# Local scores of 64 columns without a mask product, softmax sums by VectorE, and a one-instruction change per head, in a recurrent memory layer

## What was changed

The score product of each segment now goes to 64 columns, two segments of a pair one above the other in partitions (`near`, 128x4x64), and the mask product is gone. VectorE adds the mask as it takes the scores out of PSUM, reduces the maximum, and subtracts it; ScalarE takes one exponential of 128x256 in place; VectorE reduces the sums, inverts them and multiplies them by a 0/1 tile `own`, so that GpSimd's product by `prec` writes the 128x128 blocks with zeros off the diagonal. In VectorE's order the sums now come before the two `add_read` instead of behind them. The change `delta` is now formed with its sign turned, in one instruction per head in place of two per pair of heads, and the update subtracts.

```diff
--- before.py
+++ after.py
@@ -1205,8 +1205,8 @@
         wo = t.sb("m_wo", [P, NJ, HID])
         share = t.sb("m_share", [P, 2, NGRP * GH])
         se = t.sb("m_se", [P, NGRP * GH])
-        ident_b = t.sb("m_ident_b", [P, P], BF16)
-        mask_b = t.sb("m_mask_b", [P, P], BF16)
+        mask = t.sb("m_mask", [P, SEG])
+        own = t.sb("m_own", [P, 2])
         xT = [t.sb(f"m_xT{n}", [P, 2, KC, S], F32R) for n in range(PAR)]
         qT = t.sb("m_qT", [P, S])
         kT = t.sb("m_kT", [P, S])
@@ -1218,9 +1218,10 @@
         v = [t.sb(f"m_v{g}", [P, NPAIR, GH, DK]) for g in range(2)]
         am = [t.sb(f"m_am{g}", [P, NPAIR, GH, DK]) for g in range(2)]
         at = [t.sb(f"m_at{n}", [P, GH, S]) for n in range(NAT)]
+        near = t.sb("m_near", [P, NPAIR, SEG])
         pr = t.sb("m_pr", [P, NPAIR, P])
         prT = t.sb("m_prT", [P, S])
-        negm, psum_, prec = t.sb("m_negm", [P, NPAIR]), t.sb("m_psum", [P, NPAIR]), t.sb("m_prec", [P, NPAIR])
+        rowmax, psum_, prec = t.sb("m_rowmax", [P, NPAIR]), t.sb("m_psum", [P, NPAIR]), t.sb("m_prec", [P, NPAIR, 2])
         mem = t.sb("m_mem", [P, GH, WB])
         rd = t.sb("m_rd", [P, GH])
         xn, y, g2 = (t.sb("m_" + n, [P, NBLK * HID]) for n in ("xn", "y", "g2"))
@@ -1246,9 +1247,10 @@
         v_psum, v_ready, kn_psum, kn_ready = (t.sem(n) for n in ("v_psum1", "v_ready1", "kn_psum", "kn_ready"))
         sc_ready, max_raw, max_ready, p_ready, rs_ready, pn_ready = (
             t.sem(n) for n in ("sc_ready", "max_raw", "max_ready", "p_ready", "rs_ready", "pn_ready"))
+        sc_taken, sum_ready = t.sem("sc_taken"), t.sem("sum_ready")
         pt_psum, pt_ready, bt_psum, bt_ready = (t.sem(n) for n in ("pt_psum", "pt_ready", "bt_psum", "bt_ready"))
-        d_ready, rd_ready, tmp_ready, delta_ready, read_done, u_ready, mem_ready = (
-            t.sem(n) for n in ("d_ready", "rd_ready", "tmp_ready", "delta_ready", "read_done", "u_ready", "mem_ready"))
+        d_ready, rd_ready, delta_ready, read_done, u_ready, mem_ready = (
+            t.sem(n) for n in ("d_ready", "rd_ready", "delta_ready", "read_done", "u_ready", "mem_ready"))
         am_psum, at_ready, out_psum, acc_ready, stored = (
             t.sem(n) for n in ("am_psum", "at_ready", "out_psum1", "acc_ready", "s_stored"))
         END_BANKS = (5, 4, 0, 1)
@@ -1388,8 +1390,8 @@
 
             def normalise(m, h):
                 pool.wait_ge(rs_ready, m.upto(GH, h + 1))
-                p = pr
-                nc.gpsimd.tensor_tensor(p[:, :, :], p[:, :, :], prec[:, :].unsqueeze(2).broadcast_to([P, NPAIR, P]), ALU.mult).then_inc(pn_ready, 1)
+                nc.gpsimd.tensor_tensor(pr[:, :, :].rearrange("p a (i c) -> p a i c", i=2), near[:, :, :].unsqueeze(2).broadcast_to([P, NPAIR, 2, SEG]),
+                                        prec[:, :, :].unsqueeze(3).broadcast_to([P, NPAIR, 2, SEG]), ALU.mult).then_inc(pn_ready, 1)
 
             def mix(o):
                 pool.wait_ge(rows_in[o.par], 16 * 2 * GH * (o.i // PAR + 1))
@@ -1465,14 +1467,11 @@
 
                 pe.wait_ge(qk_ready, m.upto(2 * GH, 2 * h + 2))
                 if not (m.first and h == 0):
-                    pe.wait_ge(p_ready, m.upto(GH, h))
-                nc.tensor.matmul(ps[:, 6, :].rearrange("p (a c) -> p a c", a=NPAIR), ident_b[:, :],
-                                 mask_b[:, :].unsqueeze(1).broadcast_to([P, NPAIR, P]), start=True, stop=False, skip_group_check=True)
-
+                    pe.wait_ge(sc_taken, m.upto(GH, h))
                 for s in range(NSEG):
                     seg = slice(s * SEG, (s + 1) * SEG)
-                    last = nc.tensor.matmul(ps[khalf(s), 6, seg], qT[:, seg], kT[:, seg],
-                                            start=False, stop=(s >= NSEG - 2), skip_group_check=True)
+                    at_pair = slice(s // 2 * SEG, s // 2 * SEG + SEG)
+                    last = nc.tensor.matmul(ps[khalf(s), 6, at_pair], qT[:, seg], kT[:, seg], start=True, stop=True)
                 last.then_inc(sc_ready, 1)
 
             def turn_probs(m, h):
@@ -1624,10 +1623,7 @@
 
             def probabilities(m, h):
                 act.wait_ge(max_ready, m.upto(GH, h + 1))
-                for p in range(NPAIR):
-                    last = nc.scalar.activation(pr[:, p, :], ps[:, 6, p * P:(p + 1) * P], ACT.Exp,
-                                                bias=negm[:, p:p + 1], scale=float(DK) ** -0.5, accum_out=psum_[:, p:p + 1])
-                last.then_inc(p_ready, 1)
+                nc.scalar.activation(near[:, :, :], near[:, :, :], ACT.Exp, scale=float(DK) ** -0.5).then_inc(p_ready, 1)
 
             def take_turned_probs(m, h):
                 act.wait_ge(pt_psum, m.upto(GH, h + 1))
@@ -1726,13 +1722,23 @@
 
             def maximum(m, h):
                 dve.wait_ge(sc_ready, m.upto(GH, h + 1))
-                nc.vector.tensor_reduce(negm[:, :], ps[:, 6, :].rearrange("p (a c) -> p a c", a=NPAIR), AXX, ALU.max, negate=True).then_inc(max_raw, 1)
+                if h or not m.first:
+                    dve.wait_ge(pn_ready, m.upto(GH, h))
+                nc.vector.tensor_tensor(near[:, :, :], ps[:, 6, 0:NPAIR * SEG].rearrange("p (a c) -> p a c", a=NPAIR),
+                                        mask[:, :].unsqueeze(1).broadcast_to([P, NPAIR, SEG]), ALU.add).then_inc(sc_taken, 1)
+                dve.wait_ge(sc_taken, m.upto(GH, h + 1))
+                nc.vector.tensor_reduce(rowmax[:, :], near[:, :, :], AXX, ALU.max).then_inc(max_raw, 1)
                 dve.wait_ge(max_raw, m.upto(GH, h + 1))
-                nc.vector.tensor_scalar(negm[:, :], negm[:, :], float(DK) ** -0.5, None, ALU.mult).then_inc(max_ready, 1)
+                nc.vector.tensor_tensor(near[:, :, :], near[:, :, :], rowmax[:, :].unsqueeze(2).broadcast_to([P, NPAIR, SEG]), ALU.subtract).then_inc(max_ready, 1)
 
             def inv_sum(m, h):
                 dve.wait_ge(p_ready, m.upto(GH, h + 1))
-                nc.vector.reciprocal(prec[:, :], psum_[:, :]).then_inc(rs_ready, 1)
+                nc.vector.tensor_reduce(psum_[:, :], near[:, :, :], AXX, ALU.add).then_inc(sum_ready, 1)
+                dve.wait_ge(sum_ready, m.upto(2 * GH, 2 * h + 1))
+                nc.vector.reciprocal(psum_[:, :], psum_[:, :]).then_inc(sum_ready, 1)
+                dve.wait_ge(sum_ready, m.upto(2 * GH, 2 * h + 2))
+                nc.vector.tensor_tensor(prec[:, :, :], psum_[:, :].unsqueeze(2).broadcast_to([P, NPAIR, 2]), own[:, :].unsqueeze(1).broadcast_to([P, NPAIR, 2]),
+                                        ALU.mult).then_inc(rs_ready, 1)
 
             def reset_memory(n):
 
@@ -1749,25 +1755,24 @@
                     if s == 0:
                         if p == 0:
                             dve.wait_ge(v_ready, n.upto(NBLK, NBLK))
-                        nc.vector.tensor_copy(delta[0][half, hs, 0:DK], v[n.par][half, 0, hs, :]).then_inc(delta_ready, 1)
+                        nc.vector.tensor_scalar(delta[0][half, hs, 0:DK], v[n.par][half, 0, hs, :], -1.0, None, ALU.mult).then_inc(delta_ready, 1)
                         continue
                     dve.wait_ge(d_ready, n.upto(2 * NREAD, 2 * (s - 1) + p + 1))
                     nc.vector.reciprocal(rd[:, hs], region(DK, WB)[:, hs, 0]).then_inc(rd_ready, 1)
                     if s == NUPD:
                         continue
                     dve.wait_ge(rd_ready, n.upto(2 * NREAD, 2 * (s - 1) + p + 1))
-                    nc.vector.tensor_tensor(delta[s % 2][half, hs, 0:DK], region(0, DK, half)[:, hs, :], rd[half, hs].unsqueeze(2).broadcast_to([SEG, 2, DK]),
-                                            ALU.mult).then_inc(tmp_ready, 1)
-                    dve.wait_ge(tmp_ready, n.upto(2 * (NUPD - 1), 2 * (s - 1) + p + 1))
-                    nc.vector.tensor_tensor(delta[s % 2][half, hs, 0:DK], v[n.par][half, s // 2, hs, :], delta[s % 2][half, hs, 0:DK],
-                                            ALU.subtract).then_inc(delta_ready, 1)
+                    for h in (2 * p, 2 * p + 1):
+                        last = nc.vector.scalar_tensor_tensor(delta[s % 2][half, h, 0:DK], region(0, DK, half)[:, h, :], rd[half, h:h + 1],
+                                                              v[n.par][half, s // 2, h, :], ALU.mult, ALU.subtract)
+                    last.then_inc(delta_ready, 1)
 
             def update(n, s):
                 for p in range(2):
                     hs = slice(2 * p, 2 * p + 2)
                     dve.wait_ge(u_ready, n.upto(2 * NUPD, 2 * s + p + 1))
                     dve.wait_ge(mem_ready, n.upto(2 * NSEG, 2 * s + p + 1))
-                    nc.vector.tensor_tensor(mem[:, hs, :], region(0, WB)[:, hs, :], mem[:, hs, :], ALU.add).then_inc(mem_ready, 1)
+                    nc.vector.tensor_tensor(mem[:, hs, :], mem[:, hs, :], region(0, WB)[:, hs, :], ALU.subtract).then_inc(mem_ready, 1)
 
             def add_read(o, h, bank):
                 dve.wait_ge(am_psum, o.upto(GH, h + 1))
@@ -1897,15 +1902,15 @@
```

(20 more changed lines are left out.)

## The computation

```python
def step(carry, seg):
    mem, z = carry
    qq, kk, vv = seg
    sigma_q = jax.nn.elu(qq) + 1.0
    scores = jnp.einsum('bhsk,bhtk->bhst', qq, kk) / scale
    scores = jnp.where(causal_mask, scores, -jnp.inf)      # 64 x 64, lower triangle
    att_dot = jax.nn.softmax(scores, axis=-1) @ vv
    att_mem = sigma_q @ mem / (sigma_q @ z)
    sigma_k = jax.nn.elu(kk) + 1.0
    delta = vv - sigma_k @ mem / (sigma_k @ z)
    mem_new = mem + jnp.einsum('bhsk,bhsv->bhkv', sigma_k, delta)
    z_new = z + sigma_k.sum(axis=-2, keepdims=True).transpose(0, 1, 3, 2)
    att = beta * att_mem + (1.0 - beta) * att_dot
    out = att.reshape(Bsz, SEG, H * DV) @ Wo
    return ((mem_new, z_new), out)
```

## The kernel as it stood

| | before |
|---|---|
| median of 3 runs | 3029.89 us (3027.91 to 3032.33) |
| profiled execution | 3029.7 us, span 3027.9 us |
| busy share of the span | PE 85%, PEld 62%, DVE 66%, ACT 57%, POOL 27% |
| chain that ended last | PE 37%, DVE 10%, ACT 7%, issue 3% |
| 2000 to 2500 us: busy | PE 483.71, PEld 423.56, DVE 327.61, ACT 305.86, POOL 77.36 us |
| 1600 to 1900 us: busy | PE 277.97, DVE 227.17, ACT 188.71, POOL 47.20 us |
| granted TensorE clock, both stretches | 1.00 |

### Its profile

One profiled execution on the slowest core, in us unless ns is written; L12 is line 12 of the kernel. 1 busy time (PEld: TensorE's weight loads), 2 busy tenths in 40 slices (PEclk: granted clock), 3 DMA queues, 4 the chain that ended last, 5 costly groups with the idle time before them and its releaser, 6 DMA issues.

```text
span 3027.9 us, 50790 instructions
## 1 busy us (share of the span) xinstructions
PE 2586.3 (85%) x17764; PEld 1891.7 (62%) x17764; DVE 1989.8 (66%) x6055; ACT 1713.1 (57%) x3749; POOL 808.7 (27%) x891
## 2 busy tenths in 40 slices
PE   4888499999999345299999899999999999999997
PEld 2444133334333234177787788888888888888886
DVE  3232577777776178868888776666666666666664
ACT  2443377777777122166666666665666666656663
POOL 3666265521212365211111111111111111111111
PEclk9999699999999666599999999999999999999999
DMA  2444455643331454221111211011101011010100
GB/s 83 134 152 133 132 178 189 187 134 109 110 108 45 152 188 161 93 103 57 39 57 60 81 47 39 21 38 55 44 22 38 22 36 66 20 39 20 38 12 10
DMA packets 137544, 246.20 MB, mean 81 GB/s; under 512 B 23504, under 2 KB 96720, under 8 KB 132176
## 3 DMA queue, kind: packets, MB, share of 16 engines
q1 hardware_dynamic: 123344, 215.18, 21.9%
q0 software_dynamic: 13952, 27.82, 3.0%
HBM read 158.42 MB, written 84.49 MB: 80 GB/s over the span
## 4 chain that ended last, share of the span: by engine, by line
PE 37%; DVE 10%; ACT 7%; issue 3%; DMA 0%; POOL 0%; SPq 0%; DVEq 0%; POOLq 0%
PE ps L1439 10%; PE ps L1533 7%; PE ps L1516 6%; PE ps L1493 4%; PE ps L1504 4%; DVE m_delta L1762 3%; DVE m_delta L1759 2%; PE ps L1474 2%; PE ps L1523 2%; DVE m_sk L1725 2%; ACT m_eq L1615 1%; ACT m_kT L1612 1%; PE ps L1461 1%; ACT m_at L1638 1%; ACT m_pr L1628 1%
## 5 line engine op out<-in xcount | busy, mean ns | idle before, releaser
L786 DVE CUSTOM_DVE_ANT_0 a_masked<-ps,a_behind 128x128 bf16<-128x128 f32 (+3 forms) x1024 | 446.8, 488 | 139.6 <-PE ps L672 137.9
L1439 PE MATMUL ps<-m_xT,m_wqk 128*128 128x512 f32 x1536 | 422.2, 411 | 13.0 <-DVE m_mask_b L1934 10.8
L758 ACT ACTIVATE a_p<-ps 128x1024 f32<-128x1024 f32 (+2 forms) x384 | 338.2, 882 | 149.7 <-PE ps L697 147.9
L1392 POOL TENSOR_TENSOR m_pr<-m_pr,m_prec 128x512 f32<-128x512 f32 x128 | 133.3, 1041 | 932.9 <-DVE m_prec L1735 932.9
L1646 ACT ACTIVATE m_am<-ps,m_rd 64x128 f32<-64x128 f32 x896 | 263.2, 357 | 122.3 <-DVE m_rd L1755 119.9
L1516 PE MATMUL ps<-m_delta,m_kn 128*128 128x129 f32 x1792 | 265.6, 284 | 54.8 <-DVE m_delta L1762 36.5
L1439 PEld LDWEIGHTS ps<-m_xT,m_wqk 128*128 128x128 f32 x1536 | 271.5, 190 | 60.5 <-DVE m_mask_b L1934 11.0
L672 PE MATMUL ps<-a_k,a_q 96*128 96x128 bf16 (+3 forms) x1024 | 232.7, 309 | 85.8 <-DVE a_rowmax L786 46.8
L1516 PEld LDWEIGHTS ps<-m_delta,m_kn 128*128 128x128 f32 x1792 | 239.0, 191 | 106.7 <-DVE m_delta L1762 71.4
L1770 DVE TENSOR_TENSOR m_mem<-ps,m_mem 128x258 f32<-128x258 f32 x448 | 187.1, 426 | 149.5 <-PE ps L1516 140.9
L1533 PE MATMUL ps<-m_wo,m_at 128*128 128x256 f32 x1024 | 244.3, 392 | 2.1 <-DVE m_at L1778 2.1
(11 more groups left out here) (248 smaller groups left out, 5018.1 us busy)
## 6 DMA issues: line engine op xcount, KB each, us to landing
m_xT<-xt_dram SPq DMA_DIRECT2D x32, 1024.0 KB, 4.8
parts<-p_part SPq DMA_DIRECT2D x192, 128.0 KB
a_q<-parts SPq DMA_DIRECT2D x64, 192.0 KB
a_k<-parts SPq DMA_DIRECT2D x64, 192.0 KB
values<-p_v SPq DMA_DIRECT2D x16, 544.0 KB, 4.7
a_v<-values SPq DMA_DIRECT2D x64, 136.0 KB
outs<-a_o POOLq DMA_DIRECT2D x256, 34.0 KB
a_q<-parts SPq DMA_DIRECT2D x64, 128.0 KB
```

The source lines that it names most:

```text
L758: nc.scalar.activation(pt[u % 2][:, h0:h0 + n, START[k]:START[k + 1]], src, ACT.Exp, scale=float(HD) ** -0.5).then_inc(exp_done, 1)
L786: last = nc.vector.tensor_tensor_reduce(masked[:, to:to + wide], ps[:, 4 + at % 2, h * wide:(h + 1) * wide], behind[:, S - wide:S], 1.0, - ...
L1439: last = nc.tensor.matmul(ps[:, bank, :], weights, x, start=(c == 0 and n == 0), stop=(c == KC - 1 and n == 2))
```

## A guess before measuring

TensorE was taken to bound the recurrence: 3030 - 28 (mask product) - 23 (half the waits ahead of the write) + 9 (late turning of the probabilities) = 2988 us, range 2966 to 3010.

## Measured

Change in run time: -2.9%.

The kernel after takes 2941.30 us (median of 6 runs, 2939.83 to 2948.89) against 3028.89 us before (3027.91 to 3032.33): a ratio of 0.9713, with an interval of 0.97 to 0.9725. The recurrence's first projection starts at 1288.07 us before and 1288.05 us after, so that all of it lies in the recurrence; a window there went from 52.65 to 49.68 us (2027.63 to 2080.28 before, 2043.80 to 2093.48 after, between two starts of the read-out's turns).

A forecast was written before the change was run, and what follows sets the result against it.

The forecast's parts named there:

- TensorE is the limit, and only its own work and its waits count.: In the recurrence TensorE is busy 483.7 of 500 us, VectorE and ScalarE near two thirds; only TensorE's work and waits count.
- The mask product occupies 0.22 us per head, 28 us in all, and not its listed 379 ns.: Ahead of the scores, dropping the mask product saves 0.22 us for each of 128 heads, 28 us; 379 ns includes pipeline depth.
- One instruction per head saves 0.3 us per pair of heads.: In VectorE's change, two instructions become two independent ones of half the width, 0.6 us together, saving 0.3 us per pair.
- TensorE stands 46 us ahead of the write, and half of it, 23 us, comes back.: At the memory write, TensorE's waits for the change and ScalarE's reads total about 46 us in the recurrence; 23 return.
- The difference costs 0.48 us.: In VectorE's old change, the two instructions per pair of heads take about 0.42 and 0.48 us.
- VectorE gets about as much more work as the change frees.: On VectorE, an added subtract, sum, and product per head take some 1 us, about what the change frees.
- VectorE's longer sums make the turn of the probabilities late, 9 us back.: Sums ahead of GpSimd's product take 0.8 us instead of 0.16; TensorE's turning sometimes waits, 0.07 us per head, 9 us lost.
- ScalarE's shorter exponentials let its memory reads finish earlier.: On ScalarE, four exponentials and four accumulator reads become one instruction, so memory reads finish earlier; counted within the 23 us.
- The strongest way to the other side: Longer chain over sums, GpSimd and turning, plus VectorE's queue: TensorE waits 0.4 us per head, 51 us, 3038 us; slower 0.06.
- The 15 us that its sum takes off: Last term of the slower case's sum for the whole kernel: 3030 - 28 + 51 - 15 = 3038 us.

## Afterwards

### Why the prediction had the cause and half the size

The main cause of the 87.6 us is that VectorE forms the change in one instruction per head. With that alone, put into the kernel before, the time fell from 3030.05 to 2977.14 us, by 53 us; with that alone taken back from the kernel after, it rose from 2941.30 to 3006.38 us, by 65 us. The mask product is the second cause: a product of the same size put back costs 23.5 us (2964.81 us).

Taken off, these 23.5 us leave some 12 of the 35.8 us between the kernel with the change alone (2977.14 us) and the kernel after. The lengths of the windows place them. Behind the part in which VectorE also works on the spline, from about 1820 us on, a window is 52.63 us long before, 51.09 with the change alone, 50.53 in the kernel after with the product put back, and 49.67 after. So the change is worth 1.54 us of a window there, the product 0.86, and 0.56 remain, which is 12 us in the 22 windows of that part. Nearly all of it is the memory reads that ScalarE takes out of PSUM ahead of the write: at the two steps of a window in which it had four exponentials and four accumulator reads to do first, the write still takes 1.16 us of TensorE's chain with the change alone, and 0.89 us after, which is 0.27 us twice. This third part is read from the traces; no run has the wide exponentials as its only difference.

All of the diff but the change gives 24 us (3030.05 to 3006.38 us), no more than the mask product alone. Its windows are 1.24 us shorter than before behind the spline (51.39 us), but 1.0 us longer beside it (56.77 against 55.76 us), where VectorE has the most to do. With the change in one instruction the loss beside the spline is gone (53.93 us), and so the change is worth 65 us on this side and 53 on the other.

- **TensorE is the limit, and only its own work and its waits count.** Right: from 2000 to 2500 us its busy time went from 483.71 to 491.70 us at a granted clock of 1.00, and the time fell though VectorE got no less work.
- **The mask product occupies 0.22 us per head, 28 us in all, and not its listed 379 ns.** Right within 5 us: 0.22 us in the chain, 23.5 us in the time.
- **One instruction per head saves 0.3 us per pair of heads.** The duration was right: two of them take 0.60 to 0.63 us together, where the product took 0.42 and the difference 0.48 us in the mean.
- **TensorE stands 46 us ahead of the write, and half of it, 23 us, comes back.** This step failed, and it is where the forecast lost its size: the change alone gave 53 to 65 us, and ScalarE's earlier reads some 12 us more. The 46 us were the matmuls' idle time, whose ends are modelled, and they show a part of the wait only: from 1350 to 2900 us they name the change with 31.0 us, the weight loads of the same write with 61.5 us. And there was no ground for "half". Where VectorE was really the last, all of the wait came back: in a window behind the spline the eight matmuls of one write, 1.05 us long when nothing holds them up, took 2.08 us at one step (2036.35 to 2038.43 us) and 1.55 us at another, 1.53 us too much together, and with the change alone swapped the window became 1.54 us shorter. The other two waits of a window that the rows put down to the change, 0.37 us each, were not VectorE's. TensorE's load started 0.39 us behind the end of the change and 0.11 us behind the end of a read by ScalarE, and with the change alone swapped the wait stayed, with no named releaser. So the weight loads' waits for the change fell from 61.5 to 2.8 us, but those without a name rose from 24.4 to 44.9 us.
- **The difference costs 0.48 us.** The mean hid a meeting of two engines. Of its 384 instructions 262 met no GpSimd work and took 0.42 us. Another 93 met GpSimd's copy of the key sigmas (0.48 us in the median) and 29, once a window, its second mixing product, where they took 0.99 to 1.00 us, at the very step where TensorE waited longest; in the median both kinds end 0.28 us behind the GpSimd instruction. With the mixing products alone moved some 4.5 us earlier the kernel before took 3018.55 us, 12 us less. The fused instruction reads one tensor from PSUM and one from SBUF, and no one of its 768 took more than 0.36 us, the 244 that met the copy or the mixing products included. The Trainium skill, "SBUF — State Buffer", section "Who interferes with whom", says that a VectorE instruction with two SBUF inputs and a GpSimd instruction that reads SBUF contend for a shared port pair, and one with at most one SBUF input, outside the two-port modes, does not; by that rule the old difference is exposed and the new instruction is not, and the trace agrees on both (997 ns against 360 ns at the longest).
- **VectorE gets about as much more work as the change frees.** Right: 34.5 us of a window before, 34.9 us after.
- **VectorE's longer sums make the turn of the probabilities late, 9 us back.** This did not come: from 1350 to 2900 us the weight loads of the turns wait 0.5 us in the kernel after. The shorter change lets VectorE reach the sums earlier; with the change in two instructions those loads wait 23.5 us. The sums' new place counts too: behind the two read-out additions they cost 14 us (2955.38 us).
- **ScalarE's shorter exponentials let its memory reads finish earlier.** True, and lumped with the change in the forecast. As four instructions with accumulator reads again, but of 64 columns, they cost 4.4 us (2945.72 us); the four of 128 columns cost 0.27 us at each of two steps in a window, as said above.
- **The strongest way to the other side**, 0.4 us more wait per head by the longer chain over sums and GpSimd and by VectorE's longer queue, did not happen. Something of it shows in the run with the change in two instructions, in the turns' 23.5 us and in the windows beside the spline. The 15 us that its sum takes off have no source.

The sum, in the prediction's terms: 23.5 us for the mask product instead of 28, some 65 us for the change and ScalarE's reads together instead of 23, and nothing back instead of 9.

### What to carry to other kernels

On an engine that is over 95% busy, a wait is priced at the step where it stands, from both of its rows, matmul and weight load, and by who finished last there: a row may name an engine that was long done. Where the named one was the last and gets fast enough, the whole wait comes back, not a half; where another is close behind, that one holds the rest. Two small instructions in series on the path are worth fusing even where the engine that runs them has a third of its time free. Look at the shortest, median and longest duration of the instruction on the path: a longest of twice the median names a meeting with another engine, and moving that engine's work may give part of the gain by itself (here 12 of the 53 us).

### What the runs showed of the hardware

- A VectorE difference of two SBUF tensors (64x256, fp32) that takes 0.42 us alone took 0.99 to 1.00 us beside a GpSimd product of 128x256 on SBUF that had started just before it, in 29 of 29 cases. Over all 122 that met GpSimd work in the kernel before, it ended 0.28 us behind the GpSimd instruction in the median.
- A VectorE tensor-scalar instruction of 128x512 (fp32, one SBUF tensor in, one out), 0.42 us alone, took 0.86 to 0.88 us beside the same GpSimd product, 28 times, and ended 0.28 us behind it in the median (the kernel before with the mixing products moved).
- A fused product and difference of 64x128 with one input in PSUM stayed between 0.33 and 0.36 us in all of its 768 instructions, 244 of which met GpSimd's copy or mixing products.
- A bf16 product of 128x512, listed at 0.38 us, takes 0.22 us of TensorE's chain, and 0.18 us of the kernel's time.
- Four exponentials of 128x128 with their accumulator reads hold ScalarE for 1.51 us, four of 128x64 for 1.07 us, and one of 128x256 without such a read for 0.42 us.
